# Sparse graph attention over a dense adjacency: eleven SBUF buffers moved behind the adjacency, at multiples of 512 bytes

**Profile.** How to read it: one execution, slowest core, us unless ns; L and a number is a source line. 1 busy time by engine, 2 the same in 40 slices (tenths; PEclk the granted TensorE clock), 3 DMA queues, 4 the chain that set the end, 5 groups by cost and what they waited for, 6 DMA issues and landing times.

```text
span 706.1 us, 12032 instructions
## 1 busy us (share of the span) xinstructions
PE 570.9 (81%) x3083; PEld 353.1 (50%) x3083; DVE 481.3 (68%) x2055; ACT 524.9 (74%) x429; POOL 443.9 (63%) x674
## 2 busy tenths in 40 slices
PE   0867997989999878777988887779787888978885
PEld 0322555455555545544655554455555555555464
DVE  2385578677677877776567767766667676676686
ACT  0846776887778878787778787878777878887751
POOL 2015376676677776766576667666767766677673
PEclk9999797898889999998788889999998888899998
DMA  8999999999999999999999999999999999999745
GB/s 350 330 413 426 427 425 427 412 420 424 429 426 426 429 427 427 426 428 426 428 426 428 426 426 427 428 425 428 426 430 426 427 427 427 425 428 426 325 120 150
DMA packets 34594, 285.52 MB, mean 404 GB/s; under 512 B 5528, under 2 KB 13872, under 8 KB 18064
## 3 DMA queue, kind: packets, MB, share of 16 engines
q1 hardware_dynamic: 29024, 276.83, 93.9%
q0 software_dynamic: 5120, 8.42, 3.4%
q10 hardware_dynamic: 432, 0.07, 0.1%
HBM read 283.18 MB, written 4.19 MB: 407 GB/s over the span
## 4 chain that ended last, share of the span: by engine, by line
DMA 59%; PE 16%; ACT 9%; DVE 8%; issue 5%; POOL 2%; SPq 1%; ACTq 0%; DVEq 0%; POOLq 0%
DMA adj_sb<-in_adj 55%; PE fold L766 9%; ACT adj_squared L623 8%; DMA a_sb<-in_L_gnn_a 2%; PE misc L808 2%; PE small L781 1%; PE fold L762 1%; POOL edge_row L388 1%; DMA nb<-in_x,index 1%; DVE top_map L1013 1%; DVE s_all L999 1%; DVE x_times_wa L997 1%; SPq L426 1%; PE x_att_ps L831 1%; DVE row_edge L1063 0%
## 5 line engine op out<-in xcount | busy, mean ns | idle before, releaser
L623 ACT ACTIVATE adj_squared<-adj_sb 128x4096 bf16<-128x4096 int32 x128 | 462.3, 3613 | 89.0 <-DMA adj_sb<-in_adj 87.8
L766 PE MATMUL fold<-adj_sb,bit_ident 128*128 128x512 bf16 x1024 | 307.9, 451 | 0.2 <-DMA adj_sb<-in_adj 0.2
L548 POOL DMA_INDIRECT nb<-in_x,index x160 | 165.6, 1035 | 87.2 <-issue 44.0
L766 PEld LDWEIGHTS fold<-adj_sb,bit_ident 128*128 128x128 bf16 x1024 | 111.0, 108 | 157.1 <-issue 71.3
L1013 DVE MAX8 top_map<-fold 128x8 f32<-128x512 f32 x128 | 89.5, 699 | 87.6 <-PE fold L766 85.5
L388 POOL TENSOR_SCALAR edge_row<-row_iota,edge_in 128x128 f32<-128x128 int32 x186 | 129.1, 708 | 0.0
L762 PE MATMUL fold<-col_no,ident_bf 128*128 128x512 bf16 x128 | 55.2, 431 | 82.7 <-DMA adj_sb<-in_adj 82.6
L406 POOL TENSOR_TENSOR spread<-edge_row,edge_w 128x384 f32<-128x384 f32 x58 | 51.8, 911 | 88.5 <-DVE edge_w L1169 88.5
L521 POOL TENSOR_SCALAR empty_diag<-ident,counts 128x128 f32<-128x128 f32 x64 | 40.0, 631 | 50.8 <-DVE counts L1049 34.1
L762 PEld LDWEIGHTS fold<-col_no,ident_bf 128*128 128x128 bf16 x128 | 18.6, 145 | 97.8 <-issue 69.0
L831 PEld LDWEIGHTS x_att_ps<-spread,nb 128*128 128x128 f32 x372 | 54.7, 213 | 11.9 <-issue 6.4
(11 more groups left out here) (157 smaller groups left out, 635.6 us busy)
## 6 DMA issues: line engine op xcount, KB each, us to landing
adj_sb<-in_adj SPq DMA_DIRECT2D x127, 2048.0 KB, 16.0
out<-x_sb SPq DMA_DIRECT2D x2, 1536.0 KB
nb<-in_x,index POOLq DMA_INDIRECT x160, 5.0
adj_sb<-in_adj SPq DMA_DIRECT2D x2, 1024.0 KB, 16.1
out<-x_sb SPq DMA_DIRECT2D x4, 128.0 KB
out<-x_sb SPq DMA_DIRECT2D x1, 384.0 KB
out<-x_sb SPq DMA_DIRECT2D x2, 64.0 KB
W_sb<-in_L_gnn_W ACTq DMA_DIRECT2D x1, 64.0 KB, 7.8
```

The costliest lines, as they stand in the source:

```text
L548: nc.gpsimd.indirect_dma_start(out=nb_of(j, g)[:, c, :], out_offset=None, in_=x[:, :], in_offset=bass.IndirectOffsetOnAxis(ap=index[:, g, ...
L623: nc.scalar.activation(adj_squared[:, h % 2, :], adj_sb[:, h % LOAD_SLOTS, :], ACT.Square, accum_out=half_sum[:, h:h + 1]).then_inc(square ...
L766: last = nc.tensor.matmul(fold[:, h % LOAD_SLOTS, :], bit_ident[:, b, :], adj_low[:, h % LOAD_SLOTS, b * FOLD:(b + 1) * FOLD, 0], start=Fa ...
```

**Starting point.**

| | before |
|---|---|
| median of 3 runs | 709.34 us (707.98 to 709.9) |
| profiled execution, its own time | 707.86 us |
| its span | 706.1 us |
| PE / ACT / DVE / POOL busy, share of the span | 81% / 74% / 68% / 63% |
| chain that ended last: waits for the loads of `adj_sb` | 55% |
| chain: PE fold (L766), ACT square (L623) | 9%, 8% |
| DMA: moved, mean rate over the span | 285.52 MB, 404 GB/s |
| queue of the adjacency, `x` and the output | 276.83 MB |
| queue of the gathers | 8.42 MB |
| last load of the adjacency issued | 652.8 us |

**Task.**

```python
h = input @ W                                   # x: (8192, 128) float32, W: (128, 128)
e = (h @ a1)[:, None] + (h @ a2)[None, :]
e = jnp.where(e > 0, e, ALPHA * e)
e = jnp.where(adj > 0, e, NEG)
attention = jax.nn.softmax(e, axis=1)
h_prime = attention @ h
x = _layernorm(x + jax.nn.elu(h_prime), axis=-1)
```

**Patch.** Eleven buffers are declared right behind `adj_squared`, at which point the offset from `x_sb` is 114688 bytes per partition, 224 times 512. Each of them has a size that is a multiple of 512 bytes per partition, so each begins at a multiple of 512 from there. Before, `nb`, `edge_row`, `apart`, `spread`, `x_att`, `empty_diag`, `z_exp`, `elu` and `before` stood behind small buffers of 4, 8, 128 or 200 bytes and the like. `x_sb`, `adj_sb` and `adj_squared` stay where they were. No instruction, wait or shape is changed.

```diff
         adj_squared = sb("adj_squared", [P, 2, HALF], bf16)
+        nb = sb("nb", [P, GROUPS + 1, CHUNKS, D], fp32)
+        edge_row = sb("edge_row", [P, GROUPS, PAIR, SPAN, P], fp32)
+        spread = sb("spread", [P, PAIR, SPAN, P], fp32)
+        apart = sb("apart", [P, PAIR, SPAN, P], fp32)
+        x_att = sb("x_att", [P, PAIR, P], fp32)
+        empty_diag = sb("empty_diag", [P, GROUPS, PAIR, P], fp32)
+        z_exp = sb("z_exp", [P, GROUPS, PAIR, D], fp32)
+        elu = sb("elu", [P, PAIR, D], fp32)
+        ident = sb("ident", [P, P], fp32)
+        before = sb("before", [P, P], fp32)
+        bit_ident = sb("bit_ident", [P, BITS, P], bf16)
         x_times_wa = sb("x_times_wa", [P, TILES // 8, D], fp32)
-        ident = sb("ident", [P, P], fp32)
-        bit_ident = sb("bit_ident", [P, BITS, P], bf16)
...
-        before = sb("before", [P, P], fp32)
...
-        apart = sb("apart", [P, PAIR, SPAN, P], fp32)
-        edge_row = sb("edge_row", [P, GROUPS, PAIR, SPAN, P], fp32)
-
-        nb = sb("nb", [P, GROUPS + 1, CHUNKS, D], fp32)
...
-        spread = sb("spread", [P, PAIR, SPAN, P], fp32)
-        x_att = sb("x_att", [P, PAIR, P], fp32)
-        empty_diag = sb("empty_diag", [P, GROUPS, PAIR, P], fp32)
...
-        z_exp = sb("z_exp", [P, GROUPS, PAIR, D], fp32)
-        elu = sb("elu", [P, PAIR, D], fp32)
```

**Effect.** The kernel now needs 1.2% more time.

| | before | after |
|---|---|---|
| median of 3 runs | 709.34 us | 718.31 us (717.5 to 718.4) |
| ratio to before | | 1.0124, 95% interval 1.0095 to 1.0153 |
| profiled execution, its own time; its span | 707.86 us; 706.1 us | 717.5 us; 715.6 us |
| mean DMA rate over the span | 404 GB/s | 399 GB/s |
| last ACT square (L623) starts | 670.0 us | 679.8 us |

The kernel became 9.0 us slower, and all of it was lost while the adjacency streams in. The last two lines of the table divide the span: ScalarE starts on the last half of a row tile 9.8 us later, and what follows is not longer.

A forecast was written before the change was run, and what follows sets the result against it. The prediction took the 16 DMA engines to bound the kernel until the last load. From 709.3 us it subtracted 1.3 us, a third of the gathers' excess, giving 708.0 us, with a range of 704.3 to 710.6 us.

The forecast's parts named there:

- the stretch up to the last load is bound by the DMA engines: Until the last load at 652.8 us, the 16 DMA engines bind, at share 1.01 to 1.02 and 428 to 432 GB/s.
- each row of `nb` "now" begins at a multiple of 512: `nb`, the only moved buffer written by a DMA, was said to have 512-byte rows now each beginning at a multiple of 512.
- the one effect that the prediction looked for: While the adjacency loads, aligned gathers would cost the shared DMA engines less, about 1.3 us.
- the gather queue's excess per MB: On the shared DMA engines, gathers cost 2.85 us per MB against 2.39 for loads, 3.9 us in all; a third was taken.
- The higher rate ahead of the first gather: 432 GB/s in a 13 us stretch without gathers, 428 with them, read as pointing to the gathers' excess cost.
- the part behind the last load would change by tenths: Behind the last load, an aligned destination would change the chain's wait for gathers by a few tenths at most.
- the one wait for gathers there: Behind the last load, 6.75 us, said to hold latency of five gathers in sequence more than bandwidth.
- The named way to a slower time: Several engines' accesses collide at new places; 10% on short pieces of the last 36 us gives about 712 us; slower: 0.08.
- a float32 operand is read as fast from another address: Behind the last load, no reason was seen for a float32 operand to be read faster from another address.

**Why the prediction was wrong.**

The main cause: `nb`, the target of the gathers, moved from a multiple of 512 bytes (176128) to one plus 128 (131200). Each gathered row of 512 bytes then lies over three blocks of 256 bytes and no longer two, and in a kernel whose time is set by the DMA engines that cost 9.0 us, 709.34 to 718.31. With `nb` alone moved by 128 bytes in the kernel before, it took 718.41 us against 709.10; with `nb` alone put back onto a multiple of 512 in the changed kernel, 709.67 us; and with 256 bytes in place of the 128, so that a row again lies over two blocks, 710.34 us.

- That the stretch up to the last load is bound by the DMA engines, so that only a buffer which a DMA writes can matter there, was right. Their busy share stayed at 1.01 and the rate fell from 428 to 421 GB/s, and with the ten other moved buffers at the front and `nb` behind, the time was that of the kernel before (ratio 1.0011, 0.9996 to 1.0026).
- **The step that failed:** that each row of `nb` "now" begins at a multiple of 512. It was read from the sizes of the buffers ahead, counted from `x_sb`, and `x_sb` itself begins at 16512, which is 128 past a multiple of 512. The rows were aligned before and were not after, so the one effect that the prediction looked for had the opposite sign.
- The size was wrong too. The prediction bounded the effect by the gather queue's excess per MB, 3.9 us, and took a third. The queue's own share hardly answers to the alignment (3.4% before, 3.3% after). The price shows in the loads: a packet of the adjacency that ran at the same time as a gather's took 644.5 ns on average, against 619.4 before, while one away from gathers stayed at 614.9 against 614.1. Over the span this adds up to 8.0 us per engine. One queue's share was no bound for what its packets cost the other queue.
- The higher rate ahead of the first gather, 432 GB/s in a stretch of 13 us, was taken as a sign that unaligned gathers slow the engines. In the kernel before they were aligned, and the same stretch, where no gather runs yet, gave 424 to 434 GB/s in the changed kernel and in four others that differ in the place of `nb`, with no relation to that place. It carried nothing.
- That the part behind the last load would change by tenths was right: from ScalarE's last square to the end it took 36.1 us before and 35.8 after. A part of the reason given, that an aligned target would hardly change the one wait for gathers there, 6.75 us, is not shown: that wait is no longer on the path that ends last.
- The named way to a slower time, engines that collide on the new addresses in that part, did not occur: `spread` took 1.28 us for six and the sums of neighbours 0.94, against 1.31 and 0.94. It was priced at about 712 us, under 3 us of loss; the measured loss is 9.0 us and came from elsewhere, so that the prediction had no way that led to it.
- That a float32 operand is read as fast from another address was right: the products of `nb` on VectorE took 305 ns against 303, the matmuls 295 against 296.

**What to carry to other kernels.**

Alignment is a property of the final address, so read it from the allocator's list and not from the sizes of the buffers ahead: here 16512 bytes stand before the first buffer. In a DMA-bound kernel like this one, put the target of a gather of short rows at a multiple of 256 bytes (512 gave no more that can be told from noise), and look for the cost of a badly placed one in the packets of the other queues. Then look at the large streamed buffer as well: 384 unused bytes ahead of the adjacency (and 128 behind `adj_squared`) made this kernel 0.7% faster.

**What the runs showed of the hardware that had not been expected.**

- Three blocks or two: gathered rows of 512 bytes that began 32 or 128 bytes past a multiple of 512 cost the same, 1.38% and 1.42%, and 256 bytes past cost 0.22% (interval from 0.04% below zero to 0.47%), which is not clear of nothing. Other offsets were not run. With about 16400 rows gathered (8.42 MB by 512 bytes) and 9.3 us on 16 engines, I estimate about 9 ns of engine time for each row over three blocks.
- The delay shows in load packets that run at the same time as the gather's (644.5 against 619.4 ns on average), and hardly in the gather's own (166.5 against 165.0 ns for eight rows). It is not a small one on each: between 60 and 640 us 2181 of 14433 load packets took 676 ns on average and the rest 615, where before 49 of 14629 took over 660 ns. Why the load's packet pays and not the gather's stays open.
- Rows of 16384 bytes pay as well, though less (with 4.7 us on 16 engines and 16384 rows, an estimated 5 ns each): with `adj_sb` at a multiple of 512 in place of 128 past one, the kernel took 703.95 us against 708.69, and a load packet away from gathers 611.3 ns against 614.1.
